# Routed experts: gelu written back to PSUM, weight low parts on VectorE, token transposes one step earlier

### What is the reference?

```python
def _L1_ffn_ref(x, Wr, W1, b1, W2, b2):
    B, S, H, M, E, K = (4, 512, 256, 1024, 8, 2)
    ...
    top_v, top_i = jax.lax.top_k(probs, K)
    top_v = top_v / jnp.sum(top_v, axis=-1, keepdims=True)
    out = jnp.zeros_like(x)
    for e in range(E):
        w_e = jnp.sum(jnp.where(top_i == e, top_v, 0.0), axis=-1)
        h = jnp.einsum('bsh,mh->bsm', x, W1[e]) + b1[e]
        h = jax.nn.gelu(h, approximate=False)
        y = jnp.einsum('bsm,hm->bsh', h, W2[e]) + b2[e]
        out = out + y * w_e[..., None]
    return out
...
x = x + _L0_ffn_ref(_L0_cond_ref(x, ...), ...)
x = x + _L1_ffn_ref(_L1_cond_ref(x, ...), ...)
```

### Which lines change?

Gelu goes back into the PSUM bank that it was read from; ScalarE copies the bank to `h_hi` and VectorE subtracts from the bank to make `h_lo`. VectorE makes all four low parts of the weights, one in each step. The tokens of the next tile are transposed and split in step 1 in place of step 2. The result of a tile is read from PSUM with one operation for each half, `bank * gate + b2w`, at the head of step 2, where `b2w` (the bias times the gate) is made on GpSimd. GpSimd has no low parts left in this stage.

```diff
--- before.py
+++ after.py
@@ -206,8 +206,8 @@
         b_in = [sem(f"b_in{i}") for i in range(2)]
         added = [sem(f"added{i}") for i in range(2)]
         tokens_ready, tokens_hi_done, tokens_lo_done, meta_done = sem("tokens_ready"), sem("tokens_hi_done"), sem("tokens_lo_done"), sem("meta_done")
-        moe_ready, moe_gelu, moe_lo, moe_y_ready, moe_y_taken, moe_y_done = (sem(n) for n in (
-            "moe_ready", "moe_gelu", "moe_lo", "moe_y_ready", "moe_y_taken", "moe_y_done"))
+        moe_ready, moe_gelu, moe_hi, moe_lo, moe_y_ready, b2w_done, moe_y_done = (sem(n) for n in (
+            "moe_ready", "moe_gelu", "moe_hi", "moe_lo", "moe_y_ready", "b2w_done", "moe_y_done"))
         x1_out = sem("x1_out")
 
         W_SH, W_EX, W_MO = 1, 1 + SHARED, 1 + SHARED + 2 * BATCHES
@@ -223,7 +223,8 @@
         take = pieces(big, 0)
         xt = take(2 * SUBS, ROW).rearrange("p (s u) r -> p s u r", u=SUBS)
         yt = take(2 * SUBS, D).rearrange("p (s u) d -> p s u d", u=SUBS)
-        gelu, b2r = take(2, GROUP), take(2, D)
+        b2r = take(2, D)
+        b2w = take(2 * SUBS, D).rearrange("p (s u) d -> p s u d", u=SUBS)
 
         U_PS, GL_PS, LG_PS, RANK_PS, TOTAL_PS, U0_PS = (bank[6][:, a:b] for a, b in (
             (0, 2), (4, 8), (16, 32), (32, 48), (48, 56), (64, 80)))
@@ -493,30 +494,30 @@
                 act.wait_ge(tokens_ready, t + 1)
                 act.activation(xt_hi[:, slot, :, :], bank[6].rearrange("p (c n) -> p c n", c=DC), ACT.Copy).then_inc(tokens_hi_done, 1)
 
-            def routed_step(t, slot, n_in, last, first):
+            def routed_step(t, slot, n_in, last):
 
                 act.wait_ge(b_in[slot], 32 * n_in)
                 for u in range(UNITS):
+                    if u == 1 and not last:
+                        tokens_hi(t + 1, 1 - slot)
                     act.wait_ge(moe_ready, t * UNITS + u + 1)
-                    if not first or u >= 2:
-                        act.wait_ge(moe_lo, t * UNITS + u - 1)
                     for h in range(2):
-                        act.activation(gelu[:, u % 2, h * TILE:(h + 1) * TILE], bank[u][:, h * TILE:(h + 1) * TILE], ACT.Gelu,
+                        act.activation(bank[u][:, h * TILE:(h + 1) * TILE], bank[u][:, h * TILE:(h + 1) * TILE], ACT.Gelu,
                                        bias=b1r[:, slot, 2 * u + h:2 * u + h + 1]).then_inc(moe_gelu, 1)
+                    act.wait_ge(moe_gelu, 2 * (t * UNITS + u) + 2)
+                    act.activation(h_hi[:, u, :], bank[u][:, :], ACT.Copy).then_inc(moe_hi, 1)
                     if not last:
                         split_hi(W_MO + t + 1, 1 - slot, u)
-                        if u == 2:
-                            tokens_hi(t + 1, 1 - slot)
 
             tokens_hi(0, 0)
             for q in range(2, QUARTERS):
                 split_hi(W_MO, 0, q)
-            routed_step(0, 0, 1, False, True)
-            routed_step(1, 1, 1, False, False)
+            routed_step(0, 0, 1, False)
+            routed_step(1, 1, 1, False)
             with act.Fori(1, TILES // 2) as i:
                 for slot in range(2):
-                    routed_step(2 * i + slot, slot, i + 1, False, False)
-            routed_step(TILES - 1, 0, TILES // 2 + 1, True, False)
+                    routed_step(2 * i + slot, slot, i + 1, False)
+            routed_step(TILES - 1, 0, TILES // 2 + 1, True)
 
 
         @block.vector
@@ -848,7 +849,6 @@
             for q in range(2):
                 split_lo(W_MO, 0, q)
 
-
             def tokens_lo(t, slot):
                 dve.wait_ge(tokens_hi_done, t + 1)
                 dve.tensor_tensor(xt_lo[:, slot, :, :], bank[6].rearrange("p (c n) -> p c n", c=DC),
@@ -857,46 +857,40 @@
             def results(t, slot, n_put, m):
 
                 dve.wait_ge(moe_y_ready, t + 1)
-                dve.wait_ge(b_in[slot], 32 * (n_put + 1))
+                dve.wait_ge(b2w_done, t + 1)
                 if m > 1:
                     dve.wait_ge(added[slot], 16 * SUBS * n_put)
-                dve.tensor_tensor(yt[:, slot, :, :], bank[4 + slot].rearrange("p (u d) -> p u d", d=D),
-                                  b2r[:, slot, :].unsqueeze(1).to_broadcast([P, SUBS, D]), ALU.add).then_inc(moe_y_taken, 1)
-                dve.wait_ge(moe_y_taken, t + 1)
                 for u in range(SUBS):
-                    last = dve.tensor_scalar(yt[:, slot, u, :], yt[:, slot, u, :], meta[:, slot, u, 1:2], None, ALU.mult)
+                    last = dve.scalar_tensor_tensor(yt[:, slot, u, :], bank[4 + slot][:, u * D:(u + 1) * D],
+                                                    meta[:, slot, u, 1:2], b2w[:, slot, u, :], ALU.mult, ALU.add)
                 last.then_inc(moe_y_done, 1)
 
-            def routed_step(t, slot, n_put, m, base):
-
+            def routed_step(t, slot, n_put, m):
 
                 for u in range(UNITS):
-                    T = t * UNITS + u
-                    dve.wait_ge(moe_gelu, 2 * T + 2)
-                    dve.tensor_copy(h_hi[:, u, :], gelu[:, u % 2, :]).then_inc(dve_step, 1)
-                    dve.wait_ge(dve_step, base + u + 1)
-                    dve.tensor_tensor(h_lo[:, u, :], gelu[:, u % 2, :], h_hi[:, u, :].bitcast(F32), ALU.subtract).then_inc(moe_lo, 1)
-                    if u == 1 and m >= 1:
+                    if u == 1 and m < 4:
+                        tokens_lo(t + 1, 1 - slot)
+                    if u == 2 and m >= 1:
                         results(t - 1, 1 - slot, n_put - (1 - slot), m - 1)
-                    if u < 2 and m < 4:
+                    dve.wait_ge(moe_hi, t * UNITS + u + 1)
+                    dve.tensor_tensor(h_lo[:, u, :], bank[u][:, :], h_hi[:, u, :].bitcast(F32), ALU.subtract).then_inc(moe_lo, 1)
+                    if m < 4:
                         split_lo(W_MO + t + 1, 1 - slot, u)
                     if u == 2:
                         if m >= 2:
                             dve.wait_ge(added[slot], 16 * SUBS * n_put)
                         dve.tensor_copy(meta[:, slot, :, :], xt[:, slot, :, D:ROW]).then_inc(meta_done, 1)
-                        if m < 4:
-                            tokens_lo(t + 1, 1 - slot)
 
             tokens_lo(0, 0)
-            base = steps[0]
+            for q in range(2, QUARTERS):
+                split_lo(W_MO, 0, q)
             for t in range(4):
-                routed_step(t, t % 2, t // 2, t, base + t * UNITS)
+                routed_step(t, t % 2, t // 2, t)
             with dve.Fori(2, TILES // 2) as i:
                 for slot in range(2):
-                    routed_step(2 * i + slot, slot, i, 3, base + (2 * i + slot) * UNITS)
-            routed_step(TILES - 1, 0, TILES // 2, 4, base + (TILES - 1) * UNITS)
+                    routed_step(2 * i + slot, slot, i, 3)
+            routed_step(TILES - 1, 0, TILES // 2, 4)
             results(TILES - 1, 0, TILES // 2, 3)
-            steps[0] = base + TILES * UNITS
 
 
         @block.gpsimd
@@ -974,8 +968,6 @@
                 pool.wait_ge(rows_done, CHOICES * (b + 1))
                 pool.wait_ge(slots_done, b + 1)
                 send()
-            split_set(W_MO, 0)
-
             def add_results(t, slot):
 
                 for u in range(SUBS):
@@ -983,23 +975,30 @@
                         ap=meta[:, slot, u, 0:1].bitcast(U32), axis=0), in_=yt[:, slot, u, :], in_offset=None,
                         compute_op=ALU.add).then_inc(added[slot], 16)
 
-            split_set(W_MO + 1, 1)
+            def weigh_b2(t, slot, n_in):
+
+                pool.wait_ge(b_in[slot], 32 * n_in)
+                if n_in > 1 or slot:
+                    pool.wait_ge(moe_y_done, t)
+                pool.wait_ge(meta_done, t + 1)
+                pool.tensor_tensor(b2w[:, slot, :, :], b2r[:, slot, :].unsqueeze(1).to_broadcast([P, SUBS, D]),
+                                   meta[:, slot, :, 1:2].to_broadcast([P, SUBS, D]), ALU.mult).then_inc(b2w_done, 1)
+
+            weigh_b2(0, 0, 1)
             pool.wait_ge(x1_out, 32)
-            pool.wait_ge(moe_y_done, 1)
+            weigh_b2(1, 1, 1)
             add_results(0, 0)
-            split_set(W_MO + 2, 0)
-            with pool.Fori(0, (TILES - 3) // 2) as i:
-                for slot in (1, 0):
-                    t = 2 * i + 2 - slot
-                    pool.wait_ge(added[1 - slot], 16 * SUBS * (i + 1))
-                    pool.wait_ge(moe_y_done, t + 1)
-                    split_lo(W_MO + t + 2, slot, 2)
-                    add_results(t, slot)
-                    split_lo(W_MO + t + 2, slot, 3)
-            for t in (TILES - 2, TILES - 1):
-                pool.wait_ge(added[1 - t % 2], 16 * SUBS * ((t + 1) // 2))
-                pool.wait_ge(moe_y_done, t + 1)
-                add_results(t, t % 2)
+            with pool.Fori(1, TILES // 2) as i:
+                for slot in range(2):
+                    pool.wait_ge(added[slot], 16 * SUBS * i)
+                    weigh_b2(2 * i + slot, slot, i + 1)
```

(11 more changed lines are left out.)

### Where does the old version spend its time?

One profiled execution on the slowest core, in us unless ns is written; L12 is line 12 of the kernel. 1 busy time (PEld: TensorE's weight loads), 2 busy tenths in 40 slices (PEclk: granted clock), 3 DMA queues, 4 the chain that ended last, 5 costly groups with the idle time before them and its releaser, 6 DMA issues.

```text
span 1097.2 us, 16718 instructions
## 1 busy us (share of the span) xinstructions
PE 950.1 (87%) x5950; PEld 866.2 (79%) x5950; DVE 643.9 (59%) x1064; ACT 437.3 (40%) x695; POOL 368.9 (34%) x196
## 2 busy tenths in 40 slices
PE   0578999999999999999999999619889888988885
PEld 0467777788888888899998888619789888888885
DVE  2586533432232332246788888538887777777782
ACT  1352422322332232255545444126455444544551
POOL 1463200100010010033254455135555564556653
PEclk9977999999999999999999999759998888888997
DMA  7025891110040020044445452056666665566642
GB/s 229 29 77 145 234 287 38 48 49 0 1 161 22 0 77 1 0 153 139 146 158 163 162 168 81 22 159 209 187 174 182 198 182 165 166 193 197 177 136 28
DMA packets 56021, 135.64 MB, mean 124 GB/s; under 512 B 9491, under 2 KB 26515, under 8 KB 55988
## 3 DMA queue, kind: packets, MB, share of 16 engines
q1 hardware_dynamic: 42242, 105.69, 30.3%
q0 software_dynamic: 12800, 28.50, 10.8%
q10 hardware_dynamic: 946, 1.03, 0.3%
HBM read 105.40 MB, written 29.79 MB: 123 GB/s over the span
## 4 chain that ended last, share of the span: by engine, by line
PE 55%; DVE 27%; issue 8%; DMA 3%; ACT 3%; SPq 1%; POOL 1%; DVEq 1%; ACTq 0%; POOLq 0%
PE bank L1010 17%; PE bank L1012 16%; PE bank L1011 16%; DVE h_hi L876 7%; DVE w_lo L536 5%; DVE small L753 2%; DVE big L727 2%; DMA cvec<-in_cond_v 2%; DVE big L863 1%; PE bank L1075 1%; DVE h_lo L542 1%; DVE xt_lo L854 1%; ACT big L504 1%; DVE w_lo L553 1%; DVE h_lo L878 1%
## 5 line engine op out<-in xcount | busy, mean ns | idle before, releaser
L927 POOL TENSOR_TENSOR w_lo<-raw,w_hi 128x1024 fp32r<-128x1024 f32 x86 | 230.4, 2691 | 570.1 <-ACT w_hi L349 512.3
L542 DVE SCALAR_TENSOR_TENSOR h_lo<-bank,h_hi 128x512 fp32r<-128x512 f32 x192 | 131.5, 690 | 257.7 <-ACT h_hi L354 257.1
L354 ACT ACTIVATE h_hi<-bank 128x512 fp32r<-128x512 f32 x192 | 114.4, 597 | 339.2 <-PE bank L1012 278.0
L1010 PE MATMUL bank<-act_hi,w_hi 128*128 (+2 forms) x528 | 182.6, 346 | 38.2 <-DVE w_lo L553 38.0
L1010 PE MATMUL bank<-h_hi,w_hi 128*128 128x256 f32 (+1 forms) x528 | 186.2, 353 | 5.4 <-DVE h_lo L558 3.6
L349 ACT ACTIVATE w_hi<-raw 128x1024 fp32r<-128x1024 f32 x172 | 181.0, 1055 | 0.0
L1012 PE MATMUL bank<-act_hi,w_lo 128*128 (+2 forms) x528 | 180.7, 342 | 0.0
L1011 PE MATMUL bank<-act_lo,w_hi 128*128 (+2 forms) x528 | 180.3, 341 | 0.0
L1011 PE MATMUL bank<-h_lo,w_hi 128*128 128x256 f32 (+1 forms) x528 | 179.4, 340 | 0.0
L1012 PE MATMUL bank<-h_hi,w_lo 128*128 128x256 f32 (+1 forms) x528 | 179.3, 340 | 0.0
L1010 PE MATMUL bank<-xt_hi,w_hi 128*128 128x256 f32 x368 | 116.5, 317 | 39.6 <-DVE xt_lo L854 39.6
(11 more groups left out here) (178 smaller groups left out, 1586.2 us busy)
## 6 DMA issues: line engine op xcount, KB each, us to landing
raw<-in_w_moe SPq DMA_DIRECT2D x92, 512.0 KB, 5.0
raw<-in_w_ex SPq DMA_DIRECT2D x64, 512.0 KB, 4.3
routed_x<-pad_rows POOLq DMA_DIRECT2D x2, 8385.0 KB, 39.4
raw<-in_w_sh SPq DMA_DIRECT2D x12, 512.0 KB, 4.8
big<-routed_x SPq DMA_DIRECT2D x22, 258.0 KB, 3.5
big<-in_moe_b SPq DMA_DIRECT2D x23, 128.0 KB, 3.1
big<-in_xT SPq DMA_DIRECT2D x4, 512.0 KB, 14.3
raw<-in_w_l SPq DMA_DIRECT2D x4, 512.0 KB, 15.6
```

What stands on the lines that cost most here:

```text
L354: act.activation(h_hi[:, u % RING, :], bank[u % RING][:, :], ACT.Relu).then_inc(hi, 1)
L542: dve.scalar_tensor_tensor(h_lo[:, u % RING, :], bank[u % RING][:, :], 0.0, h_hi[:, u % RING, :].bitcast(F32), ALU.max, ALU.subtract).then ...
L927: pool.tensor_tensor(w_lo[:, slot, c], raw[:, q, :], w_hi[:, slot, c].bitcast(F32), ALU.subtract)\
L1010: pe.matmul(out, a_hi, b_hi, start=start, stop=False, skip_group_check=True)
```

### What were the times without the change?

| what | value |
|---|---|
| timed runs | 1081.52, 1097.25 and 1079.6 us, median 1081.52 us |
| profiled execution: span, and the timed run that agrees with it | 1097.2 us, 1097.25 us |
| TensorE matmul busy over the span | 950.1 us, 87% |
| VectorE, ScalarE, GpSimd busy | 643.9, 437.3, 368.9 us |
| stretch 745 to 1060 us (inside the routed tiles) | TensorE busy 278.48 of 315.00 us, granted clock 0.91 |
| same stretch | VectorE busy 251.74, ScalarE 160.63, GpSimd 173.14 us, DMA share 0.64 |

### Did it help?

The edit cost 3.0% of the run time.

The changed kernel takes 1112.09 us (median of four runs, 1107.45 to 1119.19) where the kernel before takes 1080.56 us: the ratio is 1.030, with a 95% interval of 1.023 to 1.038. It is slower. The profiled execution of the kernel after has a span of 1114.2 us and took 1115.83 us.

What follows compares the result with a forecast made beforehand. TensorE was to bound routed tiles: 12.0 us plus a new wait, 13.0 to 13.6 us against 15.1, saving 33 to 46 us over 22 tiles; 30 us taken from about 1081 gave 1051 us, 80% between 1025 and 1075.

Steps and rivals of the forecast that it cites:

- The old wait: TensorE, first up product of each routed tile: 1.7 us of wait for the tokens' low part, removed by the change.
- The engines' work: Routed tiles: VectorE about 9 us and ScalarE near 11.5 us a tile, both under TensorE's 12.0 us.
- The new wait: TensorE at the earlier transposes: tokens land 3.5 us after issue, giving a wait of 1 to 1.5 us a tile.
- The clock: TensorE after the old wait: granted clock at 0.50, 13 matmuls in 3 us where 1.00 held 28.
- The sum: Routed tile: 12.0 us of TensorE work plus the new wait, 13.0 to 13.6 us against 15.1, over 22 tiles.
- the strongest way to be slower: Wait at the transposes drops the clock every tile (about 3 us): 16.5 us a tile, 1112 us; slower had chance 0.07.

### Why was the prediction wrong?

The forecast was 1051 us, faster, by a tile of 13.0 to 13.6 us. The kernel takes 1112.09 us against 1080.56 us, a ratio of 1.030 (1.023 to 1.038).

The main cause: the next tile's tokens are transposed one step (2.9 us) earlier, and their load does not land in time. The transposes wait 51.0 us for it from 750 to 1050 us, 2.7 us a tile. With only the transposes and the tokens' split put back to step 2, and everything else of the change kept, the kernel took 1039.18 us, and the waits of the transposes fell to 1.4 us. With only this part moved in the kernel before, it took 1102.95 us against 1081.72 us there.

Step by step:

- **The old wait.** It was said that TensorE loses 1.7 us a tile at the low part of the tokens and more by the clock, and that the change takes this away. Right: 33.9 us of that wait before, none after, in the same stretch. The wait and the clock were not the same in every tile, though: in the kernel before tiles of 13.1 us at full clock took turns with tiles of 17.6 us at 0.81. The trace was also of a run of 1097.25 us, 16 us above the median run, which had less to give back; the forecast allowed for that by taking 30 us off 1081, a choice and not a sum.
- **The engines' work.** It was said that VectorE (about 9 us a tile) and ScalarE (about 11.5 us) stay under the 12.0 us that TensorE needs. Right: with the transposes back in step 2 the tile took 12.5 us, and TensorE waited at most 0.2 us a tile for VectorE. These parts of the change are worth 42.5 us together (1081.72 less 1039.18 us), and the old wait goes by them alone (3.5 us of it left from 745 to 1060 us): the earlier transposes were not needed for it.
- **The new wait.** It was said that the transposes would now wait for the tokens. Right in kind, and mis-sized: this is the step that failed. The landing was taken as 3.5 us after issue, the median in the kernel before, where the quarters ahead had been issued some 3 us earlier (897.16 against 900.30 us). In the changed kernel the tokens go out only 1.8 us after the quarters (908.72 and 910.56 us), as meta is ready sooner. The load then took 4.7 us in the median and up to 6.5 us, with the DMA engines full (share 1.04). As an estimate from the medians, it lands some 6.5 us after the quarters are issued in both kernels (3.1 and 3.5 us, 1.8 and 4.7 us), so the earlier issue won nothing. The wait came to 2.7 us a tile, not 1 to 1.5. The issue itself came about when the forecast had it, 4.8 us after the end of the third up product (905.79 and 910.56 us) against 5.0.
- **The clock.** The sum had no term for it after the new wait and gave no reason for leaving it out; this failed too. A fall of the clock in every tile, and 1112 us, stood only as the strongest way to be slower. After a wait of 3.94 us the granted clock went to 0.50 and 16 matmuls fit in 3 us, where 27 fit before; after one of 2.22 us it stayed at 1.00. In 11 of 18 tiles it fell, and where it did TensorE was busy about 1.5 us longer (13.65 us in the tile from 899.50 us, 12.17 us in the one from 932.97 us, which kept the full clock). A tile of 15.8 us is 12.0 us of matmuls and transposes, 2.7 us of wait, and 1.1 us that is left for the low clock. That the time is the 1112 us of this rival is luck: it had 16.5 us a tile, with a fall of about 3 us in each and counted from the 1081 us run, where the trace has 15.8 us.

The sum was otherwise sound: with the first two weight quarters cut to a quarter of their bytes the load landed in 2.8 us, the clock stayed at 0.99, and the tile took 13.2 us, inside the forecast, with 1052.82 us in all. With 4.7 us of flight in place of 3.5 the same sum gives a wait of 2.5 us, near the 2.7 measured, and the clock's fall would have had to be counted in.

The rival that meta holds the load back fell: with meta copied a step earlier the load went out only 0.4 us sooner, counted from the bias load, and the kernel took 1149.16 us. Nor is it the order of loads within the sync engine's group alone: with meta early and the tokens ahead of the quarters they landed in 2.8 us, but the quarters came late for ScalarE (69.6 us of waits) and the kernel took 1080.02 us. What the early transposes need is a load that leaves the group: issued by ScalarE, ahead of the first quarter, it took the waits at the transposes down to 5.3 us in all from 745 to 1060 us (54.8 in the changed kernel) and the kernel to 1055.48 us. This still loses to the later transposes by 16 us, with waits of TensorE for `h_lo` and of ScalarE for weights and bias.

The Trainium skill's page "DMA: Bandwidth & Descriptors", section "Queues, rings and completion order", says that on each SDMA engine the descriptors of a queue are consumed in the order of its ring. The traces agree with that: the same 258 KB took 4.7 us in the median (6.49 us in one tile) behind two full quarters and 2.8 us behind two cut ones.

Open: why the load took 1.1 us longer (5.8 against 4.7 us) when meta was copied earlier. GpSimd's indirect adds then went out 2.2 us ahead of it, and they were never taken out. With little of the quarters ahead neither the adds nor the two quarters behind made the load slow (2.8 us with the quarters cut, both still there); what they add to it behind two full quarters was not measured.

### What carries over to other kernels?

A transfer's time from issue to landing is not a constant of its size: the same 258 KB took 2.8, 3.5 or 4.7 us in the median, with little ahead of it, with 1 MB issued 3.1 us ahead, and with 1 MB issued 1.8 us ahead. A change that makes its neighbours go out together can so make it longer. Before a consumer is moved ahead by one step, look for the slack between the load's landing and the use, for the engine that issues it in a fixed order, and for what that engine waits on first. A wait of TensorE is to be priced with the low clock that may follow it (here 1.5 us after a wait of 3.94 us, nothing after one of 2.22 us). The same change was worth 42.5 us without the earlier transposes and lost 31.5 us with them. And ask of each part of a change whether it is needed: the other parts had already taken away the wait that the earlier transposes were to remove.

### What did the runs show of the hardware?

In the kernel before, VectorE's cast from SBUF to SBUF took 0.42 us alone, but 2.88 us when GpSimd was at work on a weight quarter. The timeline of the kernel before, VectorE and then GpSimd:

```profile
902.86 2.88 DVE L876 CAST h_hi<-big 128x512 fp32r<-128x512 f32 x1 [1.75 <-ACT big L504]
...
907.51 0.42 DVE L876 CAST h_hi<-big 128x512 fp32r<-128x512 f32 x1
```

```profile
902.46 2.99 POOL L927 TENSOR_TENSOR w_lo<-raw,w_hi 128x1024 fp32r<-128x1024 f32 x1
```

The cast that began at 902.86 ended at 905.74, 0.29 us after GpSimd's operation did (905.45). The Trainium skill's page "SBUF — State Buffer", section "Who interferes with whom", calls the shared port pair of VectorE and GpSimd an exclusive lock that copies and casts can take; the trace agrees. The cast, and the copy of meta (2.37 us at 897.09 us, 0.17 us in the changed kernel), stood ahead of the low part of the tokens on VectorE: a cast of 2.61 us at 910.97 us came just before TensorE's wait of 2.73 us for it, which ended at 915.11 us. That their removal makes up most of the 42.5 us is likely, but no run took them away alone.

A load of the same 258 KB took from 2.6 to 6.8 us to land in the run with the transposes back in step 2 (median 4.8 us); what was in flight beside each of them was not taken apart.
